# Layer 0 experts of a two-layer transformer kernel: who rounds the activations, who makes the low parts

## What was changed

The high part of the activations is no longer a VectorE copy of the plain Silu result: ScalarE applies Silu a second time from the same PSUM bank, with a rounded output. The waits that protect the bank (of the up-projection two experts on, and of layer 1's first use) move to the second Silu's semaphore. The low part of the down-projection weights, dn_lo, moves from GpSimd to VectorE: for expert 0 behind up_lo(1), for expert e + 1 at the end of VectorE's round for expert e.

```diff
--- before.py
+++ after.py
@@ -600,7 +600,7 @@
                 up = W[:, expert_split(e)[0]:expert_split(e)[0] + EUP].view("p (c n) -> p c n", c=HC)
                 pe.wait_ge(M0["up_lo"], e + 1)
                 if e >= 2:
-                    pe.wait_ge(M0["act"], 2 * e - 2)
+                    pe.wait_ge(M0["a_hi"], 2 * e - 2)
                 for q in range(2):
                     for m in (2 * q, 2 * q + 1):
                         for c in range(HC):
@@ -735,7 +735,7 @@
                                                 stop=(i, m, part) == (GROUPS1 - 1, 3, 1))
                 last.then_inc(L1["y"], 1)
 
-            pe.wait_ge(M0["act"], 2 * E0)
+            pe.wait_ge(M0["a_hi"], 2 * E0)
             for i in slots():
                 new, now, old = i + 1 < GROUPS1, 0 <= i < GROUPS1, 0 <= i - 1
                 if new:
@@ -985,9 +985,11 @@
                     act.wait_ge(M0["up"], 2 * e + q + 1)
                     if e >= 2:
                         act.wait_ge(M0["a_lo"], 2 * e - 3 + q)
-                    nc.scalar.activation(hf[:, e % 2, 2 * q:2 * q + 2, :],
-                                         bank(2 * (e % 2) + q).rearrange("p (m n) -> p m n", m=2),
-                                         ACT.Silu).then_inc(M0["act"], 1)
+                    half = bank(2 * (e % 2) + q).rearrange("p (m n) -> p m n", m=2)
+                    nc.scalar.activation(hf[:, e % 2, 2 * q:2 * q + 2, :], half, ACT.Silu).then_inc(M0["act"], 1)
+                    if e >= 2:
+                        act.wait_ge(M0["y"], e - 1)
+                    nc.scalar.activation(QT.hi[:, e % 2, 2 * q:2 * q + 2, :], half, ACT.Silu).then_inc(M0["a_hi"], 1)
                 if e == 1:
                     act.wait_ge(M0["gate"], 1)
                     nc.scalar.activation(RS[:, 6, 0:TT], RS[:, 5, 0:TT], ACT.Exp).then_inc(M0["exp"], 1)
@@ -1427,6 +1429,12 @@
                 nc.vector.tensor_tensor(W.lo[:, at:at + EUP], W_raw[:, raw:raw + EUP], f32(W.hi[:, at:at + EUP]),
                                         ALU.subtract).then_inc(M0["up_lo"], 1)
 
+            def dn_lo(e):
+                at, raw = expert_split(e)[1], expert_raw(e) + EUP
+                dve.wait_ge(M0["dn_hi"], e + 1)
+                nc.vector.tensor_tensor(W.lo[:, at:at + EDN], W_raw[:, raw:raw + EDN], f32(W.hi[:, at:at + EDN]),
+                                        ALU.subtract).then_inc(M0["dn_lo"], 1)
+
             def add_expert0(e):
                 dve.wait_ge(M0["y"], e + 1)
                 if e >= 1:
@@ -1441,6 +1449,7 @@
             up_lo(0)
             split_rows(norms[1])
             up_lo(1)
+            dn_lo(0)
 
             steps0 = [0]
 
@@ -1490,10 +1499,9 @@
                 for q in range(2):
                     h, a = hf[:, e % 2, 2 * q:2 * q + 2, :], QT[:, e % 2, 2 * q:2 * q + 2, :]
                     dve.wait_ge(M0["act"], 2 * e + q + 1)
+                    dve.wait_ge(M0["a_hi"], 2 * e + q + 1)
                     if e >= 2:
                         dve.wait_ge(M0["y"], e - 1)
-                    nc.vector.tensor_copy(a.hi, h).then_inc(M0["a_hi"], 1)
-                    dve.wait_ge(M0["a_hi"], 2 * e + q + 1)
                     nc.vector.tensor_tensor(a.lo, h, f32(a.hi), ALU.subtract).then_inc(M0["a_lo"], 1)
 
             def c_lo(i):
@@ -1512,6 +1520,8 @@
                     route0()
                 if e >= 1:
                     add_expert0(e - 1)
+                if e + 1 < E0:
+                    dn_lo(e + 1)
             c_lo(0)
             add_expert0(E0 - 1)
 
@@ -1893,15 +1903,7 @@
                         nc.gpsimd.tensor_tensor(W.lo[:, O0:GW], W_raw[:, O0:GW], f32(W.hi[:, O0:GW]), ALU.subtract)\
                             .then_inc(L0["wo_lo"], 1)
 
-            def dn_lo(e):
-                at, raw = expert_split(e)[1], expert_raw(e) + EUP
-                pool.wait_ge(M0["dn_hi"], e + 1)
-                nc.gpsimd.tensor_tensor(W.lo[:, at:at + EDN], W_raw[:, raw:raw + EDN], f32(W.hi[:, at:at + EDN]),
-                                        ALU.subtract).then_inc(M0["dn_lo"], 1)
-
             norm_rows(norms[1])
-            for e in range(E0):
-                dn_lo(e)
 
 
             def wo_lo1(i):
```

## What the kernel has to compute

```python
def _L0_ffn_ref(x, Wr, Win, Wout):
    ...
    logits = xf @ Wr.T
    scores, expert = jax.lax.top_k(logits, TOP_K)
    weights = jax.nn.softmax(scores, axis=-1)
    gate = jnp.zeros((T, N_EXPERTS), dtype=xf.dtype)
    gate = gate.at[jnp.arange(T)[:, None], expert].add(weights)
    y = jnp.zeros_like(xf)
    for e in range(N_EXPERTS):
        h = jax.nn.silu(xf @ Win[e].T)
        y = y + gate[:, e:e + 1] * (h @ Wout[e].T)
    return y.reshape(orig_shape)
...
x = x + _L0_ffn_ref(_layernorm(x, axis=-1), L0_ffn_Wr, L0_ffn_Win, L0_ffn_Wout)
```

## The kernel as it stood

| | before |
|---|---|
| time, median of 3 runs | 438.92 us (438.76 to 459.29) |
| the profiled execution, span of its slowest core (4) | 436.3 us |
| spans of the eight cores | 431.0 to 436.3 us |
| granted TensorE clock, mean of core 4 | 0.887 |
| PE busy in the span | 342.6 us (79%) |
| DVE (VectorE) busy | 341.7 us (78%) |
| ACT (ScalarE) busy | 242.4 us (56%) |
| POOL (GpSimd) busy | 206.3 us (47%) |

### One profiled run, no edit

One profiled execution on the slowest core, in us unless ns is written; L12 is line 12 of the kernel. 1 busy time (PEld: TensorE's weight loads), 2 busy tenths in 40 slices (PEclk: granted clock), 3 DMA queues, 4 the chain that ended last, 5 costly groups with the idle time before them and its releaser, 6 DMA issues.

```text
span 436.3 us, 6823 instructions; the slowest of 8 cores (431.0 to 436.3 us)
## 1 busy us (share of the span) xinstructions
PE 342.6 (79%) x2290; PEld 302.2 (69%) x2290; DVE 341.7 (78%) x816; ACT 242.4 (56%) x459; POOL 206.3 (47%) x231
## 2 busy tenths in 40 slices
PE   0749777996999998972999993898889888663597
PEld 0626676886988887961999992677778777552375
DVE  2799897787698777647689988999999999814763
ACT  1423656864686778653475424666667766422353
POOL 3496676375364420025044323466676766713124
PEclk9956698996999999997899996889999999855579
DMA  7802012000030001020516261312443231304300
GB/s 204 282 6 68 32 49 62 35 2 0 2 143 4 2 9 40 2 96 0 194 56 234 59 236 28 96 48 99 146 146 140 63 113 59 115 0 172 116 0 6
DMA packets 8866, 34.51 MB, mean 79 GB/s; under 512 B 1472, under 2 KB 2048, under 8 KB 7424
## 3 DMA queue, kind: packets, MB, share of 16 engines
q1 hardware_dynamic: 8832, 34.08, 23.3%
HBM read 33.95 MB, written 0.07 MB: 78 GB/s over the span
## 4 chain that ended last, share of the span: by engine, by line
DVE 39%; PE 28%; issue 16%; POOL 7%; ACT 4%; DMA 3%; SPq 2%; DVEq 0%; POOLq 0%; ACTq 0%
PE PS L184 7%; PE PS L185 7%; PE PS L186 7%; DVE KN L1545 4%; PE PS L546 3%; DVE stat L1527 2%; POOL rr L1824 2%; DVE PT_lo L1296 2%; DVE KN L1273 2%; DVE MX L1372 2%; DVE W_lo L1427 2%; DMA W_raw<-in_w_groups 2%; DVE V L1188 2%; DVE QT_hi L1495 1%; DMA mu<-in_mask_up 1%
## 5 line engine op out<-in xcount | busy, mean ns | idle before, releaser
L1824 POOL TENSOR_TENSOR rr<-vv,vec 128x2 f32<-128x2 f32 (+1 forms) x44 | 36.5, 830 | 3.5
L904 ACT ACTIVATE prob<-PS,NM,RQ 128x640 f32<-128x640 f32 (+1 forms) x32 | 29.9, 935 | 11.1 <-DVE NM L1375 11.0
L1899 POOL TENSOR_TENSOR W_lo<-W_raw,W_hi 128x1024 fp32r<-128x1024 f32 x8 | 20.7, 2591 | 32.5 <-ACT W_hi L954 32.5
L1545 DVE TENSOR_SCALAR KN<-KN,mv,rr 128x128 f32<-128x128 f32 (+1 forms) x64 | 33.7, 574 | 2.4 <-POOL rr L1824 2.3
L890 ACT ACTIVATE prob<-prob,RC 128x640 f32<-128x640 f32 (+1 forms) x32 | 28.2, 881 | 13.0 <-DVE RC L1291 12.9
L1296 DVE TENSOR_TENSOR PT_lo<-PS,PT_hi 128x640 fp32r<-128x640 f32 (+1 forms) x32 | 28.4, 886 | 7.0 <-ACT PT_hi L884 6.9
L1372 DVE TENSOR_REDUCE MX<-PS 128x1 f32<-128x640 f32 (+1 forms) x32 | 28.2, 882 | 5.7 <-PE PS L537 5.6
L184 PE MATMUL PS<-KT_hi,QT_hi 128*128 128x512 f32 x80 | 29.8, 373 | 3.6 <-DVE QT_lo L1250 3.0
L546 PE MATMUL PS<-ident,prob 128*128 128x128 f32 x176 | 25.7, 283 | 7.0 <-DVE PT_lo L1296 7.0
L184 PE MATMUL PS<-PT_hi,V_hi 128*128 128x256 f32 x96 | 29.9, 312 | 1.4 <-DVE PT_lo L1296 1.3
L184 PE MATMUL PS<-W_hi,ctx_hi 128*128 128x256 f32 x96 | 29.4, 306 | 1.2 <-DVE ctx_lo L1328 1.1
(11 more groups left out here) (273 smaller groups left out, 1284.8 us busy)
## 6 DMA issues: line engine op xcount, KB each, us to landing
W_raw<-in_w_experts SPq DMA_DIRECT2D x8, 1024.0 KB, 5.1
W_raw<-in_w_groups SPq DMA_DIRECT2D x14, 512.0 KB, 6.5
W_raw<-in_w_groups SPq DMA_DIRECT2D x8, 768.0 KB, 5.7
W_raw<-in_w_groups SPq DMA_DIRECT2D x3, 1024.0 KB, 6.2
W_raw<-in_w_experts SPq DMA_DIRECT2D x5, 608.0 KB, 5.6
W_raw<-in_w_groups SPq DMA_DIRECT2D x8, 256.0 KB, 5.7
XS<-in_w_experts SPq DMA_DIRECT2D x2, 608.0 KB, 4.2
V<-in_w_experts SPq DMA_DIRECT2D x1, 608.0 KB, 5.3
```

Source lines behind the costliest of these rows:

```text
L904: nc.scalar.activation(probs[t][:, 0:w], PS[:, base:base + w], ACT.Exp, bias=NM[:, u % 4, 0:1], scale=RQ[:, col:col + 1], accum_out=SM[:, ...
L1545: last = nc.vector.tensor_scalar(kn[:, m, :], raw[:, m, :], mv[0:rows_, n % 2, m, 0:1], rr[0:rows_, n % 2, m:m + 1], ALU.subtract, ALU.mult)
L1824: nc.gpsimd.tensor_tensor(root, vv[0:rows_, n % 2, 0:blocks], minus_half[0:rows_, :].broadcast_to([rows_, blocks]), ALU.pow).then_inc(L["r ...
```

## On the chip

The kernel now needs 1.3% less time.

The kernel takes 432.67 us (median of 6 runs) against 438.84 us before, a ratio of 0.9866 with a 95% interval of 0.9839 to 0.9893: 6 us faster, clear of noise and under 2%. The prediction was 432.9 us. Two of the six runs after and one of the six before were slow ones (451 to 459 us), which the medians count and the ratio leaves out.

The account below looks back on a forecast made before the run. VectorE and TensorE were taken as nearly full in layer 0's experts, VectorE setting the pace and TensorE binding after the change. 438.9 - 4.0 (norm) - 2.0 (experts) = 432.9 us, between 430.3 and 436.3 us.

Parts of the forecast that it names:

- Wherever the two meet: Layer 0's experts and the norm ahead: GpSimd's dn_lo slows VectorE at every meeting, as 4.77 us against 0.73 us.
- The norm, predicted at 4.0 us: Norm ahead of the experts: two normalising operations fall from 4.77 us to 0.73 us, taking 4.0 us off the path.
- The expert loop, predicted at about 2 us: Layer 0's experts: TensorE's 1.25 us of idle time and some restarts behind waits are won, about 2 us over the stage.
- TensorE would bind: Expert loop after the change: VectorE at about 4.4 us an expert no longer sets the pace, TensorE does.
- the restarts behind waits: Expert loop: TensorE's restarts after waiting, won together with 1.25 us of idle time, about 2 us in all.
- VectorE's round: VectorE's time for one expert: 6.13 - 0.9 (copies) - 2.1 (held-up wait) + 1.2 (dn_lo), about 4.4 us.
- The costs: Each expert: rounded Silu in series, 0.6 us against the copy's 0.44; dn_lo queues on VectorE; weight loads start about as early.
- The way to a slower end: Each expert: late dn_lo delays down-projection and next weight load, costing over 6 us, some 448 us; slower by over 2%: 0.02.

## Review

### Why the prediction was right, and what it misjudged

**The main cause.** The kernel became 6 us faster because GpSimd no longer runs dn_lo, the low part of the down-projection's weights, while VectorE works. In the kernel before, a VectorE operation with its tensors in SBUF that met a dn_lo of 2.3 to 2.8 us on GpSimd was held until that instruction ended. At the norm ahead of the experts, where everything waits for VectorE, two operations took 4.77 us for 0.73 us of work, and in a middle expert a low part of activations took 2.77 us instead of 0.69. With dn_lo alone moved to VectorE, and the activations still rounded there, the kernel took 431.35 us, a ratio of 0.983 to the kernel before; the whole change has 0.987 with overlapping intervals, and both spend 55.6 us from the start of that norm to the start of the next, against 62.0 us before. With dn_lo left on GpSimd, but cut into four instructions of a quarter each, it took 432.32 us, a ratio of 0.9865. That last run shows the mechanism apart from any saving of work: same engine, same elements, only shorter holds.

The Trainium skill, page "SBUF — State Buffer", section "Who interferes with whom", calls this pair of ports between VectorE and GpSimd "an exclusive lock": whoever issues first has it for the whole instruction, and VectorE takes part with two SBUF inputs or in its two-port modes. The traces agree with that rule: the normalising operations (one SBUF tensor) and the subtractions (two) were held to the end of the GpSimd instruction, and two gated additions with one tensor from PSUM and one from SBUF ran through at their usual 0.87 us while a dn_lo was under way. That the normalising operations, with their one tensor, were in a two-port mode is inferred from their being held; no trace names the mode.

**"Wherever the two meet".** The prediction said that dn_lo slows VectorE wherever the two meet. That is too wide: those gated additions met it and lost nothing, and a low part of activations that had started 0.12 us ahead of a dn_lo took its usual 0.69 us, while that dn_lo took 2.83 us instead of 2.34. It did not touch the sum, which used only the operations that were held.

**The norm, predicted at 4.0 us.** Measured 4.26 us on the mean of the cores, 4.04 of it in the two operations. The other 0.22 lies in TensorE's four transposes, which half the cores now ran at full clock (0.66 us instead of 1.11), and was not foreseen. With GpSimd made to wait until the norm was over, and nothing else changed, that stretch fell from 8.74 to 4.54 us; with only the first two dn_lo put back on GpSimd in the changed kernel it was 8.74 us again. Right, and for the reason given.

**The expert loop, predicted at about 2 us.** Measured 2.16 us. The forecast that TensorE would bind holds: it was busy 30.00 of 30.00 us in the middle of the loop, 255 matmuls against 239. But 2.16 is the net of two terms of which only one was in the sum. TensorE ran at half clock (1.2 GHz) at the loop's start for 3.6 us on the mean of the cores before and for 4.8 us after (worked out from the granted clock, microsecond by microsecond). At half clock half of the extra 1.2 us is lost, so 0.6 us; without it the loop won about 2.8 us. The cores of the changed kernel show it side by side: the four with about 6 us at half clock needed 51.7 us for the experts, the four with 2.8 to 3.7 us needed 50.2 to 50.6. So do the kernels that kept the long idle time ahead of the loop (the second Silu alone, and the whole change with the first two dn_lo put back on GpSimd): their experts took 50.56 and 50.44 us, against 51.1 in the changed kernel. That the forecast of 2 us came out so near is therefore in part luck: the gain was under-sized and the clock's loss was not in the sum. The under-sized part is the restarts behind waits, of which the 2 us held 0.75 us besides 1.25 us of idle time. In the same stretch of 30.07 us TensorE had done 232 matmuls, and the rate after, 255 in 30 us, gives 256: 24 more, worth about 2.8 us by this estimate, so about 1.5 us behind the idle time (some matmul records can be missing from a trace). The landing within 0.3 us of the measured time is luck too, as the interval of the ratio is 2.4 us wide.

**VectorE's round.** The prediction took the copies (0.9 us) and the held-up time (2.1 us) off one expert's 6.13 us and added 1.2. Each term was near: dn_lo costs 1.22 us there. (The sum is 4.33 us, written as about 4.4; one full round in the trace after lasts 4.35 us.) What it didn't say is that either half alone frees the loop. With the copies kept, VectorE was busy 29.18 of 30 us and TensorE still never idled; with the second Silu alone and dn_lo still on GpSimd the loop won 2.7 us, and the kernel took 434.46 us. The second Silu adds nothing measurable on top of moving dn_lo: VectorE's spare time went from 0.8 to 5.8 us in 30, and TensorE needed neither.

**The costs.** That the second Silu lies in series behind the first, and that dn_lo waits its turn on VectorE, cost nothing that shows: TensorE waited for neither in the loop. The way to a slower end (a late dn_lo delays the down-projection and the next weight load) left one trace: ScalarE waited 4.3 us for weights to land, against 2.4 us before, and TensorE did not wait for it.

**What passes through.** Starting the loop 4.2 us earlier without relieving VectorE in it, by making GpSimd wait until the norm was over, gave 1.4 us back, where I had expected half a microsecond: an up_lo held for 3.42 us by a dn_lo then made TensorE wait 1.21 us, and the longer half-clock stretch took about 0.45 us of it. Here a part of the gain ahead of the stage was given back as long as VectorE, the stage's own limit, was not relieved as well.

### What to carry to other kernels

Where a light helper task sits on GpSimd beside a full VectorE, look for VectorE operations whose durations jump (0.69 to 2.77 us, 0.73 to 4.77 us) in step with a GpSimd instruction: the profile of this kernel booked the hold as busy time, so neither the busy share nor the waits showed it. What the helper costs is then its length as a hold on the critical engine, not its work, and cutting it into quarters on the same engine won as much here as moving it. Do that, or time it away from the chain, before moving other work to make room.

### What the runs showed of the hardware that I had not expected

The hold goes both ways, and by turns. With dn_lo cut into quarters, eight GpSimd instructions of 128x256 took 7.66 us at the norm and the start of the loop, where the same elements in two instructions took 4.68 us, and VectorE's pair was done in 1.54 us. A quarter took 0.72 us undisturbed and up to 1.78 us beside a long subtraction of VectorE, and each of VectorE's pair took 0.81 us instead of 0.41.

A shorter idle time of TensorE ahead of a stage went with a longer half-clock stretch at its start in some cores. Before, TensorE stood still for 7.8 us ahead of the transposes of the first up-projection's rows and then, from that up-projection on, ran 3.0 to 5.0 us at half clock; after, it stood still for about 3.75 us and half the cores needed about 6 us. One core of each, the first 6 us of the up-projection, kernel before (core 5) and after (core 1):

```profile
206.18:212.18 6.00, 6.00 (x40) 6.00 (x41) 3.06 (x5) 2.65 (x4) 0.00 (x0) 0.75 0.81 296
```

```profile
202.02:208.02 6.00, 6.00 (x29) 6.00 (x29) 2.90 (x3) 2.08 (x4) 0.00 (x0) 0.50 0.46 145
```

The granted clock was 0.75 on the mean in the one and 0.50, that is 1.2 GHz throughout, in the other, with TensorE busy in both. The transposes just ahead tell the two apart. In the timeline of PE after, first core 1, then core 5:

```profile
199.95 0.66 PE L465 MATMUL PS<-ident,V 128*128 128x128 f32 x4 [3.75 <-DVE V L1190]
```

```profile
201.26 1.11 PE L465 MATMUL PS<-ident,V 128*128 128x128 f32 x4 [3.75 <-DVE V L1190]
```

In the four cores with the long stretch (6 us) the four transposes still ran in 0.66 us, at full clock, and the clock had fallen by the time the first up-projection began; in the four with the short one (2.8 to 3.7 us) they already took 1.11 us, as in every core of the kernel before. What the clock's fall waits for was not tried.
